# Score products in eight array tiles, half of the maxima's subtractions on GpSimd, and loads regrouped in an eight-core sandwich kernel

## The chip, the cores and the metric

The kernel runs as one program on the 8 cores of one Trainium2 chip. The metric is the device time of the slowest core in microseconds (us). Each core has TensorE (PE in the profile; its weight loads are PEld), VectorE (DVE), ScalarE (ACT), GpSimd (POOL) and SyncE (SP), which here only issues DMAs.

## The reference

The input is x of 4 x 1024 x 128. Four residual blocks follow, each with a layer norm before and after it: a delta-rule attention, a six-layer transformer with local attention, a causal attention and a mixture of experts. The change lies in the second. Cut to what matters, one of its six layers is

```python
q, k, v = heads(shift_tokens(x) @ Wqkv)          # 16 heads of 64
q = rotary(l2norm(q) * q_scale, scale);  k = rotary(l2norm(k) * k_scale, 1 / scale)
# windows of 32 tokens; each sees itself and the window before it (64 keys)
sim = einsum('bhwie,bhwje->bhwij', bq, bk2) * 8.0
attn = softmax(where(mask, -max, sim), -1)
x = einsum('bhwij,bhwje->bhwie', attn, bv2) @ Wo + x
xn = layernorm(shift_tokens(x)) * g + bln
a, gate = split(xn @ W1 + b1);  x = a * gelu(gate) @ W2 + b2 + x
```

## The kernel before

Cores 2b and 2b+1 work on sequence b. Stage a (the delta rule) runs to about 180 us, stage b (the six layers) from there to about 975 us, and stages c and d follow. Stage b is a software pipeline over S = 48 blocks of 128 tokens (8 per layer), taken two at a time. Every engine runs its own list, `pair(k)` for k in `PAIRS`, in program order; each entry names a block and a part, and an entry waits for its inputs by semaphores. The order within `pair` is written out by hand for each engine and is what the software pipeline consists of: a block's work is spread over several rounds of `pair`.

One block goes through these steps. `project` (L1249) makes q, k and v in 512-column banks `PQ`, with weights and inputs split in a high and a low part: three matmuls per bank. ACT squares q and k (`square`, L1445), DVE multiplies them with the rotary tables (`chunk`, L1678 and L1681) and sums the squares (`sum_sq`), POOL adds the two rotary parts (`add`, L1150) and multiplies by the reciprocal norms (`norm`, L1159), for which it waits on `rn`; the tables `tab` come from `scale_table` on POOL, from `svec` and `rot`. PE turns the results by head pairs into the banks `PT` (`turn_qk`, L1275) and ACT copies them out (`copy_q`, L1467; `copy_k`, L1481 and L1482).

`scores` (L1289) treats two heads at a time. `copy_q` writes the queries block-diagonally into `qTz`, whose other entries are zeros from a memset on POOL, and so needs two copies of 64 partitions for each half of the heads. A score product is then 128 rows by 64 stationary columns (32 queries of each of two heads) by 64 streamed key columns; it goes to one half of the array's columns, and the next one to the other half. One half of the heads fills one bank `PS[h]`. An fp32 product is recorded as two matmuls, which follow each other in the program on the same place of the array: 64 matmuls a block.

DVE adds the mask in the bank (`masks`, L1737), takes maxima (`maxima`, L1745) and subtracts them (`shift_out`, L1754) while it moves the scores to `Sm`; ACT exponentiates (`exps`); DVE sums (`sums`) and inverts; POOL multiplies (`p_norm`, L1185); PE turns (`turn_p`, L1301); ACT copies into `PTz` (`copy_p`, L1548). `pv` (L1319) multiplies by V, and by VS, a copy of V moved down by 32 tokens by two DMAs a block (`shift_v`, L1085, on SP). `out_proj` (L1333), `residual` and the feed-forward part (`ff_turn`, `ff_norm`, `ff_back`, `ff_up` L1373, `gelu`, `gate`, `ff_down` L1384, `ff_residual`) close the layer. The feed-forward part uses the banks `PS` too.

SP also loads the projection weights in pieces of 768 columns (`load_raw`, one DMA each), the scales of a layer (`load_scales`, 8 DMAs) and the output and feed-forward weights, biases and norm vectors of a layer (`load_out`, 14 DMAs in one go, after a wait for the layer before the last). SP's queue is in program order as well.

The two lists of PE and POOL of before begin like this:

```python
# PE:   scores(2 * k - 4, 1), v_proj(2 * k - 3, 1), qk_proj(2 * k - 2, 0), out_proj(2 * k - 6), ...
# POOL: p_norm(2 * k - 10, 1), scale_table(2 * k - 7), add(2 * k - 8, 3), norm(2 * k - 8, 0), ...
```

Of the kernel before, what the change touches and what calls it, by code (L numbers as in the profile page):

```python
# [93 lines left out]
def stage_a(nc, sem, XA, zero_ident, ident_dram, x_dram, Wv, Wg, Wb, Wo, x1_dram, own, split):  # L94
# [29 lines left out]
    with ExitStack() as ctx:  # L124
# [203 lines left out]
        def _(sp):  # L328
# [11 lines left out]
            for m in range(4):  # L340
                split.load_raw(sp, m)
                if m == 1:
                    split.load_scales(sp, 0)
# [541 lines left out]

class ProjectionWeights:
# [5 lines left out]
    def __init__(self, sb, sem, Wqkv, q_scale, k_scale):  # L892
        self.W, self.q_scale, self.k_scale = Wqkv, q_scale, k_scale
        QKV, self.DH = Wqkv.shape[2], q_scale.shape[1]
# [12 lines left out]
    def load_raw(self, sp, m):  # L907
        if m >= 2:
            sp.wait_ge(self.low_ready, m - 1)
        sp.dma_start(self.raw[:, m % 2, :], self.W[m // self.NWP, :, self.piece(m)[1]]).then_inc(self.raw_in[m % 2], 16)  # L910

    def load_scales(self, sp, l):
        DH = self.DH
        for t, (src, lo) in enumerate([(self.q_scale, 0), (self.q_scale, 1), (self.k_scale, 0), (self.k_scale, 1)]):
            for a in range(2):
                f = (a + lo) % 2
                sp.dma_start(self.svec[:, l % 2, t, a * DH // 2:(a + 1) * DH // 2],
                             src[l, f * DH // 2:(f + 1) * DH // 2].partition_broadcast(P)).then_inc(self.svec_in[l % 2], 16)

    def high(self, act, m):  # L920
        k, cols = self.piece(m)
        act.wait_ge(self.raw_in[m % 2], 16 * (m // 2 + 1))
# [9 lines left out]
def stage_b(nc, sem_of, XA, identf, Wqkv, q_scale, k_scale, Wo, ln_g, ln_b, W1, b1, W2, b2, rot_dram, mask_dram, split, front):  # L932
# [9 lines left out]
    DH = q_scale.shape[1]  # L942
# [21 lines left out]
    with ExitStack() as ctx:  # L964
# [15 lines left out]
        b1c = sb("b1c", [P, 2, 2 * len(FK)])  # L980
        gcol = sb("gcol", [P, 2])
        ghalf = sb("ghalf", [P, 2])
        bcol = sb("bcol", [P, 2])
        b2c = sb("b2c", [P, 2])
# [14 lines left out]
        qTz = sb("qTz", [P, NP, 4, 2, WIN])  # L999
# [11 lines left out]
        PTz = sb("PTz", [P, NP, 2, 2, 2, WIN])  # L1011
# [20 lines left out]
        clamped, logged, seeded, newton, rn_ready = (  # L1032
            sem("clamped"), sem("logged"), sem("seeded"), sem("newton"), sem("rn_ready"))
        summed, normed, qk_turned, qk_copied = sem("summed"), sem("normed"), sem("qk_turned"), sem("qk_copied")
        scored, masked, max_ready, ps_shifted, exped, p_summed, rinv_ready, p_normed = (
            sem("scored"), sem("masked"), sem("max_ready"), sem("ps_shifted"), sem("exped"), sem("p_summed"),
# [13 lines left out]
        FF_LOADS = 2 + 3 * len(FK) + 3  # L1050
        PAIRS = range(-8, S // 2 + 11)
# [11 lines left out]
        def _(sp):  # L1063
# [6 lines left out]
            def load_out(l):  # L1070
                k = l % 2
                sp.dma_start(wo[:, k, :, :], Wo[l].rearrange("(c p) n -> p c n", p=P)).then_inc(ff_in[k], 16)
                sp.dma_start(w1[:, k, :], W1[l]).then_inc(ff_in[k], 16)
                for c, n in enumerate(FK):
                    sp.dma_start(w2[0:n, k, c, :], W2[l, c * P:c * P + n, :]).then_inc(ff_in[k], 16)
                    for a in range(2):
                        sp.dma_start(b1c[0:n, k, 2 * c + a:2 * c + a + 1],
                                     b1[l:l + 1, a * FI + c * P:a * FI + c * P + n].rearrange("l p -> p l")).then_inc(ff_in[k], 16)
                for dst, src in ((gcol, ln_g), (bcol, ln_b), (b2c, b2)):
                    sp.dma_start(dst[:, k:k + 1], src[l:l + 1].rearrange("l p -> p l")).then_inc(ff_in[k], 16)  # L1080

            def shift_v(s):
                sp.wait_ge(v_copied, 2 * s + 2)
                if s >= 2:
                    sp.wait_ge(pv_mm, 2 * s - 2)  # L1085
# [1521 lines left out]
```

## Time and profile before

| | before |
|---|---|
| median of 3 runs | 1097.23 us (1097.09 to 1098.97) |
| profiled execution | 1098.67 us |
| its span, slowest core (core 4) | 1096.9 us (cores 1088.3 to 1096.9) |
| busy in the span: PE, PEld | 898.2 us (82%), 760.1 us (69%) |
| DVE, ACT, POOL | 941.8 (86%), 824.6 (75%), 785.3 (72%) |

Shares over the whole span mix stages. Stage b is read from windows within it; the engines' own timelines then give the time from the start of one instruction to the start of the next, which is what an instruction costs on an engine that doesn't wait. A recorded duration is longer than that, since the next instruction starts before the last one has written everything.

### The profile page before, as it was taken

How to read it: one execution, taken by the hardware profiler on the slowest of the kernel's cores; microseconds unless marked ns; L12 is line 12 of the kernel's file. 1: busy time of each engine (PE TensorE's matmuls, PEld its weight loads, DVE VectorE, ACT ScalarE, POOL GpSimd, SP SyncE). 2: the span in 40 equal slices, each digit the busy share in tenths (PEclk: the TensorE clock that was granted, in tenths of full speed). 3: DMA queues.
4: the chain of work that ended last, by engine and by line, in shares of the span. 5: the costliest groups of instructions: out<-in, count | busy, mean ns of one | idle time of the engine just before them, and what ended most of it. 6: DMA issues, size and time to landing. Idle time of an engine off the chain costs nothing. (4 is left out here: it accounts for less than half of the span.)

```text
span 1096.9 us, 28286 instructions; the slowest of 8 cores (1088.3 to 1096.9 us)
## 1 busy us (share of the span) xinstructions
PE 898.2 (82%) x10175; PEld 760.1 (69%) x10175; DVE 941.8 (86%) x2341; ACT 824.6 (75%) x1724; POOL 785.3 (72%) x763
## 2 busy tenths in 40 slices
PE   3243102799999999999999999999999999965496
PEld 2132001588888888888888888888888888844495
DVE  8997994899999999999999999999999999456634
ACT  4344233599999999999999999999999998734343
POOL 3975763799888889888888898888888887202200
PEclk8557555699999999999999999999999999968699
DMA  2001003231111131112212131111211101023000
GB/s 78 2 1 29 7 8 102 69 87 54 54 45 36 55 92 55 45 50 85 50 34 60 55 93 45 47 57 39 62 40 40 40 28 34 21 69 108 1 1 11
DMA packets 43758, 51.85 MB, mean 47 GB/s; under 512 B 17318, under 2 KB 32228, under 8 KB 43620
## 3 DMA queue, kind: packets, MB, share of 16 engines
q1 hardware_dynamic: 43620, 50.04, 16.2%
q8 instruction: 83, 1.36, 0.5%
q14 instruction: 55, 0.45, 0.2%
HBM read 24.07 MB, written 0.79 MB: 23 GB/s over the span
## 5 line engine op out<-in xcount | busy, mean ns | idle before, releaser
L1150 POOL TENSOR_TENSOR b_qk<-b_qk,b_m 128x512 f32<-128x512 f32 x192 | 246.5, 1284 | 24.5 <-DVE b_m L1681 23.8
L1159 POOL TENSOR_TENSOR b_qk<-b_qk,b_rn 128x512 f32<-128x512 f32 x192 | 198.5, 1045 | 62.1 <-DVE b_rn L1723 62.0
L1678 DVE TENSOR_TENSOR b_qk<-b_PQ,b_tab 128x512 f32<-128x512 f32 x192 | 130.1, 678 | 25.0 <-ACT b_sq L1445 23.6
L1681 DVE TENSOR_TENSOR b_m<-b_PQ,b_tab 128x512 f32<-128x512 f32 x192 | 130.4, 679 | 0.5 <-POOL b_qk L1150 0.5
L1689 DVE TENSOR_REDUCE b_ss<-b_sq 128x8 f32<-128x512 f32 x192 | 125.7, 674 | 0.9 <-ACT b_sq L1445 0.9
L1445 ACT ACTIVATE b_sq<-b_PQ 128x512 f32<-128x512 f32 x192 | 114.3, 596 | 13.8 <-PE b_PQ L1249 9.7
L1275 PE MATMUL b_PT<-zero_ident,b_qk 128*128 128x128 f32 x768 | 121.7, 281 | 1.2 <-POOL b_qk L1159 0.6
L1185 POOL TENSOR_TENSOR b_Sm<-b_Sm,b_rinv 128x512 f32<-128x512 f32 x96 | 100.3, 1045 | 20.4 <-DVE b_rinv L1770 20.4
L1548 ACT COPY b_PTz<-b_PT 64x512 f32<-64x512 f32 x192 | 110.8, 577 | 5.0 <-PE b_PT L1301 2.9
L1467 ACT COPY b_qTz<-b_PT 64x512 f32<-64x512 f32 x192 | 110.6, 576 | 2.0 <-PE b_PT L1275 0.3
L1289 PEld LDWEIGHTS b_PS<-b_kT,b_qTz 128*64 128x64 f32 x3072 | 95.4, 138 | 18.2 <-issue 15.7
L1289 PE MATMUL b_PS<-b_kT,b_qTz 128*64 128x64 f32 x3072 | 105.4, 224 | 1.0 <-ACT b_kT L1482 0.9
L1275 PEld LDWEIGHTS b_PT<-zero_ident,b_qk 128*128 128x128 f32 x768 | 88.6, 142 | 18.8 <-POOL b_qk L1159 1.7
L1319 PE MATMUL b_PO<-b_PTz,b_VS 128*64 128x64 f32 x1536 | 99.4, 228 | 0.0
L1333 PEld LDWEIGHTS b_PO<-b_OT,b_wo 128*128 128x128 f32 x768 | 93.1, 192 | 3.6 <-ACT b_OT L1559 0.4
L1319 PE MATMUL b_PO<-b_PTz,b_V 128*64 128x64 f32 x1536 | 94.8, 222 | 0.0
L1333 PE MATMUL b_PO<-b_OT,b_wo 128*128 128x128 f32 x768 | 93.6, 275 | 0.1
L1319 PEld LDWEIGHTS b_PO<-b_PTz,b_VS 128*64 128x64 f32 x1536 | 77.5, 137 | 20.7 <-issue 19.0
L1249 PE MATMUL b_PQ<-wh,b_xh 128*128 128x512 f32 x144 | 73.3, 509 | 15.2 <-POOL b_xl L1136 9.0
L1373 PE MATMUL b_PS<-b_xnT,b_w 128*128 128x256 f32 (+1 forms) x288 | 78.3, 398 | 0.7 <-issue 0.7
L1319 PEld LDWEIGHTS b_PO<-b_PTz,b_V 128*64 128x64 f32 x1536 | 78.0, 138 | 0.0
L1249 PE MATMUL b_PQ<-b_wh,b_xh 128*128 128x512 f32 x144 | 71.1, 494 | 0.0
(332 smaller groups left out, 2409.9 us busy)
## 6 DMA issues: line engine op xcount, KB each, us to landing
b_VS<-b_V SPq DMA_DIRECT2D x48, 384.0 KB, 3.5
raw<-in_L_ffn_Wqkv_dram SPq DMA_DIRECT2D x24, 384.0 KB, 4.9
b_VS<-b_V SPq DMA_DIRECT2D x48, 128.0 KB, 3.7
b_wo<-in_L_ffn_Wo_dram SPq DMA_DIRECT2D x6, 512.0 KB
d_w<-in_L_ffn_W_dram SPq DMA_DIRECT2D x2, 1024.0 KB, 9.0
b_w<-in_L_ffn_W_dram SPq DMA_DIRECT2D x6, 341.0 KB
a_X<-in_L_attn_x_dram SPq DMA_DIRECT2D x2, 512.0 KB, 5.3
b_rot<-in_rot_dram SPq DMA_DIRECT2D x1, 768.0 KB, 8.1
```

Of the source, the lines that this page charges most:

```text
L1150: pool.tensor_tensor(x, x, m2[:, c % 2, :], ALU.add).then_inc(summed, 1)
L1159: pool.tensor_tensor(x, x, rn[:, s % 2, 8 * c:8 * c + 8].unsqueeze(2).broadcast_to([P, 8, DH]), ALU.mult)\
L1249: mm = pe.matmul(bank[:, :], x[:, s // 2 % 2, t0:t0 + P], w[l % 2][:, col:col + 512], start=(n == 0), stop=(n == len(parts) - 1))
L1275: mm = pe.transpose(PT[g % 2][:, p * P:(p + 1) * P], qk[:, s % 2, (4 * g + p) * P:(4 * g + p + 1) * P], identf[:, :])
L1289: mm = pe.matmul(PS[h][HALF * i:HALF * i + HALF, P * p + HALF * u:P * p + HALF * u + HALF], qTz[:, 4 * h + p, w, :, :].rearrange("p a t -> ...
L1319: mm = pe.matmul(out[:, i], v, PTz[:, 4 * h + p, i, a, :, :].rearrange("p u t -> p (u t)"), start=True, stop=True)
L1333: mm = pe.matmul(PO[0][:, 0:P], wo[:, l % 2, p, :], OT[:, p, :], start=(p == 0), stop=(p == NP - 1))
L1445: act.activation(sq[:, c % 2, :], PQ[c % 2][:, :], ACT.Square).then_inc(squared, 1)
L1548: ins = act.copy(PTz[r, 4 * h:4 * h + 4, :, :, u, :].rearrange("p c i a t -> p (c i a) t"), PT[h][r, :].rearrange("p (c t) -> p c t", t=WIN))
L1678: dve.tensor_tensor(qk[:, s % 2, c * 512:(c + 1) * 512].rearrange("p (h d) -> p h d", d=DH), src, ctab, ALU.mult)
L1681: dve.tensor_tensor(m2[:, c % 2, :].rearrange("p (h a d) -> p h a d", a=2, d=DH // 2), swapped, stab, ALU.mult)\
L1689: dve.tensor_reduce(ss[:, 8 * c:8 * c + 8, 0], sq[:, c % 2, :].rearrange("p (h d) -> p h d", d=DH), AX.X, ALU.add)\
```

## The change

Scores: `copy_q` copies a half of the heads whole, in one copy of 128 partitions, into `qT`, without zeros; `qTz` and its memset go. A product is then one head: 64 rows (the head's own half of the partitions) by 32 stationary columns by 64 streamed columns, in one of eight tiles of the array of 64 rows by 32 columns. `scores(s)` issues all 64 products (128 recorded matmuls) of a block in one go, the heads of the lower partitions into `PS[0]`, those of the upper into `PS[1]`; consecutive products go to the eight tiles in turn. It waits for all four copies of q and k and for both banks.

Softmax: for `PS[0]` nothing changes. For `PS[1]`, `masks` writes to `Sm` instead of back to the bank, `maxima` reads `Sm`, and the subtraction is done by POOL in place (`shift`, new). `PTz` is laid out by bank, with both halves copied before `pv` starts.

Loads: the vectors of all layers come in one DMA (`LayerVectors`), the scales of a layer in one, the projection weights in halves of a piece, the output and feed-forward weights in 8 parts spread over half a layer, and V is moved by four DMAs a block, each after its own half of `copy_v`.

Orders: the lists of `pair` of all engines are written anew, and `PAIRS` is two rounds shorter.

```diff
-        PAIRS = range(-8, S // 2 + 11)
+        PAIRS = range(-7, S // 2 + 10)
...
-            def scores(s, h):
+            def scores(s):
...
-                pe.wait_ge(qk_copied, 4 * s + 3 + h)
-                take(PS[h], ps_shifted, 2 * s + h + 1)
-                for p in range(4):
+                pe.wait_ge(qk_copied, 4 * s + 4)
+                take(PS[0], ps_shifted, s + 1)
+                take(PS[1], masked, 2 * s + 2)
+                for c in range(4):
                     for u in range(2):
                         for i in range(2):
-                            w = 2 * u + i
-                            lo = WIN * w
-                            mm = pe.matmul(PS[h][HALF * i:HALF * i + HALF, P * p + HALF * u:P * p + HALF * u + HALF],
-                                           qTz[:, 4 * h + p, w, :, :].rearrange("p a t -> p (a t)"),
-                                           kT[:, 4 * h + p, s % NK, lo:lo + 2 * WIN], start=True, stop=True)
+                            for b in range(2):
+                                for a in range(2):
+                                    r, w, lo = slice(HALF * a, HALF * a + HALF), 2 * u + i, HALF * i + WIN * b
+                                    mm = pe.matmul(PS[a][lo:lo + WIN, P * c + HALF * u:P * c + HALF * u + HALF],
+                                                   qT[r, s % 2, 2 * c + b, WIN * w:WIN * w + WIN],
+                                                   kT[r, 2 * c + b, s % NK, WIN * w:WIN * w + 2 * WIN], start=True, stop=True)
...
+            def shift(s):
...
+                pool.wait_ge(max_ready, 2 * s + 2)
+                pool.tensor_tensor(x, x, mx[:, s % 2, 8:16].unsqueeze(2).broadcast_to([P, 8, HALF]), ALU.subtract)\
+                    .then_inc(sm_shifted, 1)
...
-                for a in range(2):
-                    r = slice(HALF * a, HALF * a + HALF)
-                    ins = act.copy(qTz[r, 4 * h:4 * h + 4, :, a, :].rearrange("p c w t -> p (c w) t"),
-                                   PT[h][r, :].rearrange("p (c t) -> p c t", t=WIN))
-                ins.then_inc(qk_copied, 1)
+                act.copy(qT[:, s % 2, 4 * h:4 * h + 4, :].rearrange("p c t -> p (c t)"), PT[h][:, :]).then_inc(qk_copied, 1)
...
-            pool.memset(qTz[:, :, :, :, :], 0.0).then_inc(zeroed, 1)
...
             for s in range(S):
-                shift_v(s)
                 l, m = s // NJ, s // 2 + 6
...
+                for a in range(2):
+                    shift_v(s, a)
+                    if a == 0 and m < NWP * DEPTH:
+                        split.load_raw(sp, m, s % 2)
+                    if a == 1 and later and s % NJ == 0:
+                        load_scales(l + 1)
+                    if later and s % NJ >= 4:
+                        load_out(l + 1, 2 * (s % NJ - 4) + a)
```

The new list of POOL, which the prediction speaks of, is, in order (the block is given against 2k): add -6/1, norm -7/2, add -6/2, shift -8, norm -7/3, scale_table, p_norm -8/0, add -6/3, p_norm -8/1, norm -6/0, -6/1, -6/2, add -5/0, norm -6/3, shift -7, add -5/1, -5/2, p_norm -7/0, x_low, p_norm -7/1, ff_norm, scale_table, norm -5/0, add -5/3, norm -5/1, add -4/0, w_low. On PE, `scores` stands twice in a round, and the eight parts of `pv` and `scores` together form five separate groups, where before they formed seven.

## Rows read from the trace of the kernel before

**Rows 1.** page of the slowest core: span, busy time, then the span in forty slices

```profile
span 1096.9 us, 28286 instructions; the slowest of 8 cores (1088.3 to 1096.9 us)
...
PE 898.2 (82%) x10175; PEld 760.1 (69%) x10175; DVE 941.8 (86%) x2341; ACT 824.6 (75%) x1724; POOL 785.3 (72%) x763
...
PE   3243102799999999999999999999999999965496
```

**Rows 2.** windows, core 4, steady stretch: busy us of each engine, clock, DMA share

```profile
300.00:331.00 31.00, 31.00 (x393) 26.51 (x392) 29.32 (x67) 29.02 (x60) 27.30 (x26) 1.00 0.18 49
...
sum 372.00, PE 372.00 PEld 318.20 DVE 351.83 ACT 348.74 POOL 327.60; mean PE 31.00 PEld 26.52 DVE 29.32 ACT 29.06 POOL 27.30
```

**Rows 3.** waits, core 4, 300 to 700 us: who waited for whom, us, times, longest

```profile
POOL b_qk L1159 <- DVE b_rn L1723: 36.3, 26, 2.2
...
ACT b_kT L1481 <- PE b_PT L1275: 9.6, 25, 0.6
...
DVE b_gg L1830 <- PE b_PS L1373: 8.3, 13, 0.6
```

**Rows 4.** timeline, core 4, engine PE: start us, length us, line, operation

```profile
402.83 1.03 PE L1373 MATMUL b_PS<-b_xnT,b_w 128*128 128x256 f32 x4
403.69 1.95 PE L1333 MATMUL b_PO<-b_OT,b_wo 128*128 128x128 f32 x16
405.48 0.60 PE L1275 MATMUL b_PT<-zero_ident,b_qk 128*128 128x128 f32 x4
...
420.35 0.60 PE L1301 MATMUL b_PT<-zero_ident,b_Sm 128*128 128x128 f32 x4
420.88 2.09 PE L1289 MATMUL b_PS<-b_kT,b_qTz 128*64 128x64 f32 x64
422.90 0.50 PE L1249 MATMUL b_PQ<-b_wh,b_xh 128*128 128x512 f32 x1
423.23 0.39 PE L1249 MATMUL b_PQ<-b_wl,b_xh 128*128 128x512 f32 x1
423.46 0.39 PE L1249 MATMUL b_PQ<-b_wh,b_xl 128*128 128x512 f32 x1
```

**Rows 5.** timeline, core 4, engine PE, 30 ns at a score group's head

```profile
420.88 0.28 PE L1289 MATMUL b_PS<-b_kT,b_qTz 128*64 128x64 f32 x2
```

**Rows 6.** timeline, core 4, engine ACT: query copies beside a full-width copy

```profile
402.71 1.16 ACT L1467 COPY b_qTz<-b_PT 64x512 f32<-64x512 f32 x2
403.89 0.60 ACT L1445 ACTIVATE b_sq<-b_PQ 128x512 f32<-128x512 f32 x1
...
408.18 0.59 ACT L1454 COPY b_V<-b_PQ 128x512 f32<-128x512 f32 x1
408.66 0.27 ACT L1495 ACTIVATE b_lnss<-b_nt 128x32 f32<-128x32 f32 x1
```

**Rows 7.** timeline, core 4, engine DVE: spacing around one subtraction of the maxima

```profile
418.15 0.68 DVE L1754 TENSOR_TENSOR b_Sm<-b_PS,b_mx 128x512 f32<-128x512 f32 x1
418.75 1.27 DVE L1689 TENSOR_REDUCE b_ss<-b_sq 128x8 f32<-128x512 f32 x2
```

**Rows 8.** timeline, core 4, engine POOL: two products by a broadcast, and their neighbours

```profile
415.00 2.04 POOL L1159 TENSOR_TENSOR b_qk<-b_qk,b_rn 128x512 f32<-128x512 f32 x2
417.00 1.29 POOL L1150 TENSOR_TENSOR b_qk<-b_qk,b_m 128x512 f32<-128x512 f32 x1
```

**Rows 9.** windows, core 4, the pipeline's first full stretch

```profile
219.00:250.00 31.00, 29.93 (x385) 25.39 (x384) 30.36 (x63) 28.32 (x58) 29.92 (x28) 0.96 0.34 98
```

**Rows 10.** waits of SP's queue, core 4, 300 to 700 us

```profile
SPq L1085 <- PE b_PO L1319: 311.4, 25, 17.2
```

**Rows 11.** timelines at the start of stage b: POOL, then SP

```profile
189.45 1.80 POOL L1226 MEMSET b_qTz<- 128x2048 f32 x1
191.75 1.41 POOL L1127 TENSOR_TENSOR b_tab<-b_rot,svec 128x256 f32<-128x256 f32 x2 [0.50 <-DMA b_mask<-in_mask_dram]
...
217.97 0.64 SPq L1086 DMA_DIRECT2D b_VS<-b_V  x1
```

More of the change, by code:

```diff
@@ L340, in _ @@
             for m in range(4):
-                split.load_raw(sp, m)
+                for part in range(2):
+                    split.load_raw(sp, m, part)
                 if m == 1:
@@ L1068, in load_scales, with load_out @@
                 split.load_scales(sp, l)
-            def load_out(l):
+            def load_out(l, part):
                 k = l % 2
[L1072 to L1080, printed above, removed]
@@ L1082, in shift_v @@
-            def shift_v(s):
-                sp.wait_ge(v_copied, 2 * s + 2)
-                if s >= 2:
+                if l >= 2 and part == 0:
+                    sp.wait_ge(wo_mm, NJ * (l - 1))
+                    sp.wait_ge(ff_added, NJ // 2 * (l - 1))
+                if part < 4:
+                    r = slice(part * NP // 4, (part + 1) * NP // 4)
+                    sp.dma_start(wo[:, k, r, :], Wo[l].rearrange("(c p) n -> p c n", p=P)[:, r]).then_inc(ff_in[k], 16)
+                elif part < 6:
+                    r = slice((part - 4) * FI, (part - 3) * FI)
+                    sp.dma_start(w1[:, k, r], W1[l, :, r]).then_inc(ff_in[k], 16)
+                else:
+                    for c in range(2) if part == 6 else range(2, len(FK)):
+                        n = FK[c]
+                        sp.dma_start(w2[0:n, k, c, :], W2[l, c * P:c * P + n, :]).then_inc(ff_in[k], 16)
@@ L1089, in _ @@
             sp.dma_start(rot[:, 0:2], rot_dram[:, 0:2]).then_inc(rot_in, 16)
             sp.dma_start(rot[:, 2:NJ], rot_dram[:, 2:NJ]).then_inc(tables_in, 16)
-            split.load_raw(sp, NWP)
-            split.load_raw(sp, NWP + 1)
+            for m in (NWP, NWP + 1):
+                for part in range(2):
+                    split.load_raw(sp, m, part)
             sp.dma_start(mask[:, :, :], mask_dram).then_inc(tables_in, 16)
-            load_out(0)
+            vectors.load(sp, tables_in)
@@ L1095, in _ @@
+            for part in range(8):
+                load_out(0, part)
             load_scales(1)
-            load_out(1)
+            for part in range(8):
+                load_out(1, part)
             front.load(sp, 0)
-            sp.wait_ge(zeroed, 8)
+            sp.wait_ge(zeroed, 7)
             for s in range(S):
-                shift_v(s)
                 l, m = s // NJ, s // 2 + 6
-                if s % 2 == 0 and m < NWP * DEPTH:
-                    split.load_raw(sp, m)
-                if 1 <= l < DEPTH - 1 and s % NJ == 0:
-                    load_scales(l + 1)
-                if 1 <= l < DEPTH - 1 and s % NJ == 4:
-                    sp.wait_ge(wo_mm, NJ * l)
-                    sp.wait_ge(ff_added, NJ // 2 * l)
-                    load_out(l + 1)
+                later = 1 <= l < DEPTH - 1
+                for a in range(2):
[6 more added lines that the diff above has]
+                        load_out(l + 1, 2 * (s % NJ - 4) + a)
@@ L2501, in _, with sandwich @@
             last_sum(1)
[L2504 to L2505 removed]
+def sandwich(nc, x, Wv, Wo, Wg, Wb, Wqkv, Wo2, W1, W2, w_q, w_k, w_v, gate, EW1, Eb1, EW2, Eb2,
+             ident, rot, mask, order, scales, layer_vectors, tri, pick, out):
     B, T, D = x.shape
```

379 lines of the change are left out of this document (202 added, 177 removed).

## The prediction

> **What bounds the kernel now.** I read the page first for the stages [rows 1]: PE is dense from the eighth slice (about 219 us) to about 950 us. This is stage b, and all that the change touches runs in it or just before it. Next the windows: cut into stretches of 31.0 us, stage b shows the same counts of instructions over and over (twelve such stretches from 300 to 672 us), so one round of the pipeline, two blocks, takes 31.0 us [rows 2]. There PE is busy all of the time at the full granted clock, DVE 29.32, ACT 29.06, POOL 27.30 us. From 219 to 950 us these are 731 / 31.0 = 23.6 rounds.
>
> Busy PE time is modelled and overlaps, so I add up what a round costs PE by the distance from start to start [rows 4]. 36 projection matmuls at 0.23 us: 8.3. 52 transposes at 0.11 (423 ns for four of them and the change to the next work): 5.7. 32 matmuls of `out_proj` at 0.112 (1.79 us for 16): 3.6. 18 of the feed-forward part at 0.215 (0.86 us for four): 3.9. Scores and `pv`, 128 matmuls each: the block of 64 takes 2.02 us; at one column a piece that is half of what the same rate gives them one after the other: `out_proj` needs 112 ns for 128 streamed columns, so 64 columns should take 56 ns and 64 such matmuls 3.6 us. Two halves of the array therefore run at the same time, and a product (two matmuls on one half) is done every 58 ns: 32 x 58 = 1.87 us a block. Twice that for scores and for `pv`: 7.5. The other 0.15 us of the 2.02, and the 0.09 by which the group starts later than a fifth transpose would, are what entering a group of another array shape costs: 0.24 us, seven groups: 1.7. Sum 8.3 + 5.7 + 3.6 + 3.9 + 7.5 + 1.7 = 30.7 of 31.0 us. PE sets the round. The waits agree: ACT and DVE wait for PE's banks, and POOL's 36.3 us of waiting (2.8 a round) stands before `norm`, where it has nothing else in its list [rows 3]. POOL loses 31.0 - 27.3 = 3.7 us a round in all, DVE 1.7, ACT 1.9.
>
> **The change, part by part, for one round.**
>
> PE: the score matmuls double from 128 to 256, each still streaming 64 columns. With the eight tiles all at work, each tile gets 8 products a block, at the two tiles' rate of today 2 x 58 ns each: 0.93 us a block, 1.9 a round instead of 3.7. Five groups instead of seven: -0.5. PE then needs 30.7 - 1.9 - 0.5 = 28.3. No row shows more than two tiles at once, so this is the open price; the bounds are 0.93 us a block and 64 x 58 ns = 3.74, which holds when a product gets its turn only every 58 ns, as now. I take 0.93: the head of a score group has two matmuls within 30 ns [rows 5]. Were matmuls started strictly in the program's order, these would be the two of one product on one half, which can't start within 30 ns when 64 columns take 56. So the second half's first matmul was started ahead of the first half's second one, and that is what eight tiles need. How far ahead it may reach is not shown.
>
> ACT: two copies of 64 partitions take 1.18 us from start to start with the next, a full-width copy 0.48 [rows 6]. Four pairs become four copies: -2.8, ACT needs 26.3.
>
> DVE: two of four subtractions go, at 0.60 us from start to start [rows 7]: -1.2, so 28.1. `masks` and `maxima` of the second bank keep their number and sizes; that they write to or read from `Sm` I cost at nothing, since `sum_sq`, which reads such a tile, stands at the same 0.6 [rows 7]; bounds -0.2 to +0.2, covered by DVE's 1.7 us of idle time.
>
> POOL: two subtractions of 128x512 by a broadcast, the form of `norm`: two took 2.00 us up to the next start [rows 8]. 27.3 + 2.0 = 29.3. POOL becomes the busiest engine. Behind each `shift` in POOL's list stand `norm` and, a little later, `p_norm`; `exps` of the second half and all that follows it waits for `shift`. A POOL op in front of it costs that chain 1.0 to 1.8 us, and the new list gives the softmax of a block a good half of a round, about as before.
>
> SP: four DMAs for V a block instead of two, the weights in more pieces. SP waits 311 us of 400 for `pv` of two blocks before [rows 10], so the issues are covered; no engine waits for VS in this stretch. `load_raw` can now hold up the second half of `shift_v` behind its wait for `low_ready`, as `w_low` has moved to the end of POOL's round; it ends about half a round before `pv` of that block needs VS. Cost 0, bounds 0 to 1 us. The waits for the layer before the last in `load_out` are for work that lies half a round back. The far smaller number of small loads matters at the start alone.
>
> Start: the memset of `qTz` (1.80 us) goes, but POOL then waits for the mask's transfer up to 191.75 anyway [rows 11]; SP's first move of V comes at 217.97 [rows 11], earlier after the change, before the first `pv` can run. Fill and drain I leave at nothing, bounds -3 to +3 us.
>
> **The sum.** The round falls from PE's 31.0 to what POOL needs. Bounds: 29.3 with no idle time; 29.3 / 0.965 = 30.4 at the density that POOL reached in the first full stretch, 29.92 of 31 [rows 9]. A tightest engine can do better than that in a settled round: PE has 30.7 of 31.0, which for POOL is 29.6. I take the middle, 30.0. Gain 1.0 x 23.6 = 23.6 us. Against the profiled execution (1098.67 us, 1.8 of it around the span) that is 1075; the median of the runs lies 1.4 us below the profiled one, so 1097.2 - 23.6 = 1073.6, put at 1074. The bound 29.3 gives 1057, 30.4 gives 1083.
>
> **Rivals.** (1) The tiles overlap half as well, four at a time: 1.87 us a block, PE 28.3 + 1.9 = 30.2, with its 0.3 of losses 30.5: -0.5 x 23.6, 1085. For it: nothing shows that the array starts matmuls that far out of order. (2) The score matmuls get dearer: other PE work is 30.7 - 3.7 - 0.5 = 26.5, plus 0.3; 256 matmuls bring the round over 31.0 from 16 ns each on, where now it is 29 on two halves. If each keeps its 29 ns, PE needs 26.5 + 7.5 + 0.3 = 34.3: +3.3 x 23.6 = 78, 1175. Against it stands the reading of [rows 5]; for it, that the two matmuls of a product still follow each other on one tile. The Trainium skill, "TensorE: Matmul & The Clock Gate", section "The mechanism" under Part 3, has matmuls start and end strictly in program order whatever their tile; by that rule this rival would hold, at its 1175. The head of the score group in [rows 5] disagrees with it. (3) POOL keeps its waits for `rn` and the others: 29.3 + 3.7 = 33.0, +2.0 x 23.6 = 47, 1144; it decides from 1.7 us of idle time a round. For it: 2.8 us of these waits are the time from the last `sum_sq` through ACT's seeds to DVE's `root`, and the new list still has `add` -6/3, one `p_norm`, then `norm` -6/0. Against it: POOL ran with 1.1 us of idle time in 31 where it was behind [rows 9], and it will be behind. (4) The gains on single engines meet a wait that the trace of before doesn't show, and the round stays at 31.0: 1097.
>
> **How the numbers follow.** Forecast 0.58, at 1057 to 1083. Rival (1) 0.13, at 1083 to 1095. Rival (2) 0.13, at 1120 to 1175. Rival (3) 0.10, at 1100 to 1144. Rival (4), no change, 0.06. Faster by over 0.2% (2.2 us, about what a measurement of this kernel can tell from no change): 0.58 + 0.13 = 0.71. Same 0.06. Slower 0.13 + 0.10 = 0.23. The forecast, (1), (4) and the near end of (3) hold 0.8, so the range goes from 1057 to 1108.
>
> **What would show it.** Right: rounds of about 30.0 us in the windows, POOL at 29 or more busy us of it and PE waiting for POOL; a score group of 128 matmuls in about 1.1 us with its entry; query copies half as many; DVE's subtractions at 48. Wrong in step PE: score groups of 2 us (rival 1) or near 4 us (rival 2), with PE still dense and all others waiting for it. Wrong in step POOL: rows of POOL waiting for `rn` of 2 us and more a round while PE has gaps. Durations of POOL's `shift` over 1.1 us, or a DMA among those who end a wait of PE, would show a cost that I put at nothing.

## The result, and the profile after

The changed kernel takes 1082.9 us (median, 1081.6 to 1085.8) against 1098.1 us of the kernel before on the same chip: ratio 0.9869, 95% interval 0.9853 to 0.9885, so by the ratio 14 us or 1.3% faster (the medians lie 15 us apart). 1074 was forecast. Ratios here and below are of executions in which neither die was held at a lower clock.

The page of the changed kernel (slowest core: span; busy time; PE in forty slices; the queues), which answers to [rows 1]:

```profile
span 1082.0 us, 34333 instructions; the slowest of 8 cores (1067.2 to 1082.0 us)
...
PE 863.2 (80%) x13247; PEld 730.0 (67%) x13247; DVE 921.7 (85%) x2293; ACT 758.7 (70%) x1628; POOL 827.9 (77%) x810
...
PE   2233011789999999999999999999999999766496
...
q8 instruction: 107, 1.75, 0.7%
```

ACT has lost 66 us and POOL has gained 43; PE has 30% more matmuls and less busy time. To see the rounds I take the tile view of `b_xl`: `x_low` runs once a round, and the view gives the number of its instructions, the duration of one (ns, least, median, most), and the starts of the first and the last. First the kernel before, 250 us to the end:

```profile
L1136 POOL TENSOR_TENSOR b_xl<-XA,b_xh x21: 722/734/756, 263.7 to 891.3; 128x256 fp32r<-128x256 f32 x21
```

That is (891.3 - 263.7) / 20 = **31.38 us** a round, not the 31.0 that the prediction read from equal counts [rows 2]. The same view of the changed kernel, over the same twenty rounds and over two of them (320 to 390 us):

```profile
L1154 POOL TENSOR_TENSOR b_xl<-XA,b_xh x21: 720/734/762, 264.3 to 877.7; 128x256 fp32r<-128x256 f32 x21
L1154 POOL TENSOR_TENSOR b_xl<-XA,b_xh x3: 729/732/762, 327.9 to 387.0; 128x256 fp32r<-128x256 f32 x3
```

The mean round is 30.67 us, 0.71 less than before; twenty rounds give 14.2 us, which is nearly the whole gain. But two of these rounds took 29.55 us each. The rounds are not alike any more: on this core they go 32.7, 30.9, 29.6, 29.5, 32.1, 31.5, 30.2, 29.6 us and so on. Twenty rounds of 29.55 us would have been 22 us shorter still. So there are two questions: what sets 29.55, and what makes the others longer.

Windows of the changed kernel (length, busy us and instructions of PE, PEld, DVE, ACT, POOL, granted clock, DMA share, GB/s), one undisturbed round and one stretch with a long one:

```profile
330.50:360.10 29.60, 29.55 (x524) 25.50 (x523) 28.76 (x65) 26.70 (x56) 29.43 (x29) 1.00 0.19 56
...
391.50:422.00 30.50, 28.39 (x506) 24.20 (x505) 26.37 (x61) 24.71 (x53) 27.78 (x27) 0.94 0.23 67
```

In the first, PE is dense again (29.55 of 29.60 us), and POOL is nearly so (29.43). In the second every engine has lost time, PE too, and the granted clock is 0.94. The timeline of PE shows an undisturbed score group, and then what happened in the second window (start us, length us, line, operation, count, in brackets the idle time before it):

```profile
327.77 1.48 PE L1319 MATMUL b_PS<-b_kT,b_qT 64*32 64x64 f32 x128
329.18 0.50 PE L1277 MATMUL b_PQ<-b_wh,b_xh 128*128 128x512 f32 x1
...
406.23 1.41 PE L1319 MATMUL b_PS<-b_kT,b_qT 64*32 64x64 f32 x121
409.62 0.31 PE L1319 MATMUL b_PS<-b_kT,b_qT 64*32 64x64 f32 x7 [1.98 <-issue]
...
411.81 0.78 PE L1277 MATMUL b_PQ<-b_wh,b_xh 128*128 128x512 f32 x1
412.38 0.63 PE L1277 MATMUL b_PQ<-b_wl,b_xh 128*128 128x512 f32 x1
```

An undisturbed group holds PE for 329.18 - 327.77 = **1.41 us**; the group of half as many matmuls before held it for 2.02 [rows 4]. At 406.23 the group stops after 121 matmuls, and nothing that the profile knows ("issue") is waited for during 2 us. From 411 us on the projection's matmuls start 0.57 us apart where 0.32 is usual. The granted clock is then 0.50, which is the lower of its two levels (1.2 GHz):

```profile
411.00:414.00 3.00, 3.00 (x12) 2.40 (x10) 3.00 (x6) 2.73 (x7) 1.38 (x3) 0.50 0.02 5
```

On this core the clock falls so behind four of the stops and nowhere else between 250 and 890 us; in the kernel before it does not fall there. The DMA view of 407.2 to 409.7 us (bytes a second in forty slices; then queue, packets, MB) has one single packet, at 407.3 us, on the queue that brings instructions:

```profile
GB/s 0 262 0 0 0 0 0 0 0 0 0 0 0 0 0 0 0 0 0 0 0 0 0 0 0 0 0 0 0 0 0 0 0 0 0 0 0 0 0 0
...
q8 instruction: 1, 0.02, 2.5%
```

By the page this queue moved 1.75 MB in 107 packets, 16 KB each, while PE ran 2 x 13247 loads and matmuls. The page of the kernel before has 2 x 10175 of these and

```profile
q8 instruction: 83, 1.36, 0.5%
```

so 24 packets more stand beside 6144 PE instructions more: 256 in each. A score group now has 128 loads and 128 matmuls, so it uses up a packet's worth in 1.4 us. Such stops, with 1.9 to 2.5 us of idle time, stand at blocks 5, 13, 23, 31 and 41 on all eight cores; on six of the cores one to three more, of 0.7 to 2.4 us, stand at blocks 15, 33, 34 or 42, as at block 15 here. A packet that comes during a group is not enough for a stop: on this core that happens in a dozen groups that run through as well. What shows the cause is the first experiment.

The waits of the changed kernel from 300 to 700 us (who waits for whom; us, times, longest), which answer to [rows 3], and below them those of SP's queue [rows 10]:

```profile
ACT b_sq L1473 <- PE b_PQ L1277: 28.1, 16, 2.5
PEld b_PS L1319 <- issue: 10.2, 17, 2.1
...
POOL b_Sm L1190 <- DVE b_mx L1776: 8.6, 7, 2.0
DVE b_PS L1767 <- PE b_PS L1319: 7.9, 10, 1.4
PE b_PS L1319 <- issue: 6.8, 4, 2.0
...
POOL b_xn L1202 <- DVE b_rn L1748: 2.6, 12, 0.2
```

```profile
SPq L1100 <- PE b_PO L1349: 140.0, 13, 12.6
SPq L926 <- POOL wl L939: 99.1, 8, 12.8
```

POOL's 36.3 us before `norm` are gone: what is left of waiting for `rn` is 2.6 us, in `ff_norm`. SP now spends its free time partly before `load_raw`. The groups of instructions behind the single terms, 300 to 700 us (count, busy us, mean ns):

```profile
L1491 ACT COPY b_qT<-b_PT 128x512 f32<-128x512 f32 x52 | 30.2, 581 | 0.0
L1785 DVE TENSOR_TENSOR b_Sm<-b_PS,b_mx 128x512 f32<-128x512 f32 x27 | 18.5, 686 | 0.5
L1190 POOL TENSOR_TENSOR b_Sm<-b_Sm,b_mx 128x512 f32<-128x512 f32 x26 | 27.2, 1046 | 8.8 <-DVE b_mx L1776 8.6
```

The copies of the queries are half as many at 581 ns each, DVE has half of the subtractions, POOL's take 1046 ns.

### The profile page after: what moved, and what is told of

Same layout as the page of the kernel before. It is cut to its first block and busy times, and to the rows that moved or that the text cites. A ratio compares the mean times of both kernels' runs of the same rounds, so it can differ in the third digit from the quotient of the medians.

```text
span 1082.0 us, 34333 instructions; the slowest of 8 cores (1067.2 to 1082.0 us)
## 1 busy us (share of the span) xinstructions
PE 863.2 (80%) x13247; PEld 730.0 (67%) x13247; DVE 921.7 (85%) x2293; ACT 758.7 (70%) x1628; POOL 827.9 (77%) x810
## 3 DMA queue, kind: packets, MB, share of 16 engines
q8 instruction: 107, 1.75, 0.7%
## 5 line engine op out<-in xcount | busy, mean ns | idle before, releaser
L1177 POOL TENSOR_TENSOR b_qk<-b_qk,b_rn 128x512 f32<-128x512 f32 x192 | 198.7, 1046 | 2.6 <-DVE b_rn L1748 2.6
L1714 DVE TENSOR_REDUCE b_ss<-b_sq 128x8 f32<-128x512 f32 x192 | 127.9, 677 | 9.2 <-ACT b_sq L1473 8.5
L1303 PE MATMUL b_PT<-zero_ident,b_qk 128*128 128x128 f32 x768 | 115.9, 280 | 2.8 <-POOL b_qk L1177 1.6
L1303 PEld LDWEIGHTS b_PT<-zero_ident,b_qk 128*128 128x128 f32 x768 | 93.6, 143 | 25.8 <-POOL b_qk L1177 4.4
L1212 POOL TENSOR_TENSOR b_Sm<-b_Sm,b_rinv 128x512 f32<-128x512 f32 x96 | 100.3, 1045 | 12.0 <-DVE b_rinv L1801 11.9
L1349 PE MATMUL b_PO<-b_PTz,b_VS 128*64 128x64 f32 x1536 | 97.0, 227 | 1.7 <-ACT b_PTz L1572 1.3
L1319 PE MATMUL b_PS<-b_kT,b_qT 64*32 64x64 f32 x6144 | 73.0, 225 | 12.7 <-issue 11.4
L1277 PE MATMUL b_PQ<-wh,b_xh 128*128 128x512 f32 x144 | 69.8, 485 | 16.1 <-POOL b_xl L1154 8.1
L1319 PEld LDWEIGHTS b_PS<-b_kT,b_qT 64*32 64x32 f32 x6144 | 64.2, 105 | 21.5 <-issue 17.4
L1403 PE MATMUL b_PS<-b_xnT,b_w 128*128 128x256 f32 (+1 forms) x288 | 73.6, 393 | 0.7 <-issue 0.7
L1277 PE MATMUL b_PQ<-b_wh,b_xh 128*128 128x512 f32 x144 | 67.6, 469 | 0.0
L1190 POOL TENSOR_TENSOR b_Sm<-b_Sm,b_mx 128x512 f32<-128x512 f32 x48 | 50.2, 1045 | 21.2 <-DVE b_mx L1776 20.9
```

The source lines that it names most:

```text
L1177: pool.tensor_tensor(x, x, rn[:, s % 2, 8 * c:8 * c + 8].unsqueeze(2).broadcast_to([P, 8, DH]), ALU.mult)\
L1277: mm = pe.matmul(bank[:, :], x[:, s // 2 % 2, t0:t0 + P], w[l % 2][:, col:col + 512], start=(n == 0), stop=(n == len(parts) - 1))
L1303: mm = pe.transpose(PT[g % 2][:, p * P:(p + 1) * P], qk[:, s % 2, (4 * g + p) * P:(4 * g + p + 1) * P], identf[:, :])
L1319: mm = pe.matmul(PS[a][lo:lo + WIN, P * c + HALF * u:P * c + HALF * u + HALF], qT[r, s % 2, 2 * c + b, WIN * w:WIN * w + WIN], kT[r, 2 * c ...
L1349: mm = pe.matmul(out[:, i], v, PTz[:, a, 2 * h + p // 2, i, p % 2, :, :].rearrange("p u t -> p (u t)"), start=True, stop=True)
L1714: dve.tensor_reduce(ss[:, 8 * c:8 * c + 8, 0], sq[:, c % 2, :].rearrange("p (h d) -> p h d", d=DH), AX.X, ALU.add)\
```

## The experiments

### The stops: is it the instruction stream?

**e2_phase.** 128 more instructions ahead of the loop of stage b; nothing in the loop changes, only where in the program each score group stands.

```diff
+            for n in range(32):
+                r = slice(HALF * (n % 2), HALF * (n % 2) + HALF)
+                pe.matmul(PT[0][r, 0:HALF], identf[:, 0:HALF], identf[:, 0:HALF], start=True, stop=True)
             for k in PAIRS:
                 pair(k)
```

> 32 small products into a bank that nobody uses yet, ahead of stage b's first projection where PE waits anyway: 128 more PE instructions, so all later ones stand half a chunk further in a stream of 256-instruction chunks. Theory A: the long gaps move to the score groups of blocks 9, 19, 27, 37 and 45 (first group of a round, beginning 15 to 40 instructions ahead of the place where the stream broke), and blocks 5, 13, 23, 31, 41 have none; time as the changed kernel, 1083 plus or minus 4 us. Rival B: the gaps stay at blocks 5, 13, 23, 31 and 41.

Ratio 0.9904 [0.9875, 0.9934]. The stops moved to blocks 9, 19, 27, 37 and 45, as was expected of them, and on every core there is none at the old places. One at block 47, of 1.9 to 2.4 us, and a short one in the first group (0.5 to 0.8 us) had not been expected. PE's timeline at block 9:

```profile
343.70 1.35 PE L1319 MATMUL b_PS<-b_kT,b_qT 64*32 64x64 f32 x113
347.23 0.34 PE L1319 MATMUL b_PS<-b_kT,b_qT 64*32 64x64 f32 x15 [2.18 <-issue]
```

So the stop hangs on the place in the program, not on the data, the weights' loads or the block: PE runs out of instructions. The Trainium skill, "Advanced Engine Details and Errata", section "ISA Cache", has instructions held in lines of 16 KB, 256 of them in a line; the packets of 16 KB agree. How many lines PE has ahead no run here shows.

**e1_split.** The group is issued in two halves with other PE work between them, so that it uses up the stream more slowly.

```diff
-            def scores(s):
+            def scores(s, part):
...
-                for c in range(4):
+                for c in range(2 * part, 2 * part + 2):
...
-                scores(2 * k - 3)
+                scores(2 * k - 3, 0)
                 turn_p(2 * k - 4, 1)
                 qk_proj(2 * k - 1, 2)
+                scores(2 * k - 3, 1)
...
-                scores(2 * k - 2)
+                scores(2 * k - 2, 0)
                 qk_proj(2 * k, 0)
                 v_proj(2 * k - 1, 1)
+                scores(2 * k - 2, 1)
```

> Each block's 128 score matmuls are issued in two parts of 64, with two to three pieces of other PE work between them. Theory A (PE's instruction stream runs dry: a score group is 256 instructions, loads and matmuls together, which PE uses up in 1.4 us, faster than the next chunk of 256 arrives): no gap over 1 us is left within score groups, undisturbed rounds stay at 29.6 us, the mean round falls from 30.5 to 29.8 or less, about 1068 us. Rival B (the gaps belong to these places in the layers, not to the rate at which instructions are used): gaps of 2 us stay in the same rounds, and two more changes of array shape cost PE 0.5 us a round: 1083 to 1090 us.

Ratio 1.0181 [1.0124, 1.0238]: slower. The stops of 2 us did go, but three to six of 0.5 to 1.2 us are left on each core, in parts of blocks 5, 13, 23, 31, 33 and 41; theory A had none over 1 us. And the rounds became 31.8 us, which neither theory had. The waits, 300 to 700 us:

```profile
DVE b_PS L1771 <- PE b_PS L1320: 29.6, 25, 1.9
```

DVE waits for the scores in every block, 1.2 us each time, where the changed kernel has 10 such waits with 7.9 us. By PE's timeline the second part now ends 1.5 to 1.8 us later than a whole group would, and the two cost PE 0.25 us more, 0.5 us a round. The most likely reading is that the softmax's chain has no room for the later end; no run separates this from the second entry into the tiles. A failed remedy, then, and it says nothing against the cause: split groups still stop in the same blocks, but for a shorter time.

**e9_phase_kept.** The group stays whole; seven times, 64 instructions (products of P and V, issued twice) shift the program so that no odd block's group lies at the bad place.

```diff
-                for p in range(4):
+                again = 4 if h == 1 and s in (3, 9, 17, 23, 29, 37, 43) else 0
+                for p in (*range(again), *range(4)):
```

> The products of P and V of the second half of blocks 3, 9, 17, 23, 29, 37 and 43 are issued twice (the same values into the same place): 64 more instructions on PE each time, so that no odd block's score group covers the places of the program at which the instruction stream ran dry. Theory A, the stops of 2.1 to 2.5 us in about every fifth score group and the rounds in which the kernel recovers from them make the mean round 30.67 us instead of 29.6: the stops go, nearly all rounds are 29.5 to 30.0 us, the seven repeats cost up to 0.95 us each where PE has no slack, and the time is 1059 to 1070 us. Rival B, the long rounds come from the clock or from loads and the stops only coincide with them: long rounds stay at the same places, and with the added work the time is 1083 to 1090 us.

Ratio **0.9733** [0.9704, 0.9762], about 1069 us: better than both kernels, with all that the reference asks for and some work done twice. The twenty rounds:

```profile
L1154 POOL TENSOR_TENSOR b_xl<-XA,b_xh x21: 721/738/752, 261.3 to 865.1; 128x256 fp32r<-128x256 f32 x21
```

and what is left of the score groups' waiting for instructions, 300 to 700 us, against 10.2 and 6.8 us in the changed kernel:

```profile
PEld b_PS L1319 <- issue: 2.6, 13, 0.3
```

30.19 us a round, 0.5 less; the undisturbed ones stay at 29.55, those with a repeat take 30.4 to 31.8. No score group stops any more on any core, but one stop of 2.0 to 2.2 us is left on all of them, right behind a group and in front of `turn_p`:

```profile
463.84 0.63 PE L1331 MATMUL b_PT<-zero_ident,b_Sm 128*128 128x128 f32 x4 [2.21 <-issue]
```

The round in which it lies, without a repeat, takes 31.9 us. So the stops and what follows them cost the change some 15 us or more ((0.9869 - 0.9733) x 1098).

### What sets an undisturbed round?

**e3_half_shift** was to take load from POOL by giving DVE the even blocks' subtraction, in place in SBUF.

```diff
-                shift(2 * k - 8)
...
+            def shift_in(s):
...
+                dve.tensor_tensor(x, x, mx[:, s % 2, 8:16].unsqueeze(2).broadcast_to([P, 8, HALF]), ALU.subtract)\
+                    .then_inc(sm_shifted, 1)
```

> Of the two subtractions that a round gives to POOL, the one for even blocks is done on DVE again (in place in SBUF). POOL needs 28.3 us a round instead of 29.3, DVE 28.7 instead of 28.1. Theory (POOL sets the undisturbed round of 29.6): undisturbed rounds fall to about 29.0, about 1072 us, gaps in score groups stay. Rival (a chain of waits through all engines sets the round): undisturbed rounds stay at 29.6 and POOL's idle time grows by 1 us, 1083 us.

Ratio 1.043 [1.0373, 1.0487]: inconclusive for POOL, since the price of the DVE instruction was wrong. DVE's groups, 300 to 700 us, with both inputs in SBUF and with one in PSUM:

```profile
L1794 DVE TENSOR_TENSOR b_Sm<-b_Sm,b_mx 128x512 f32<-128x512 f32 x12 | 40.8, 3401 | 0.4
...
L1784 DVE TENSOR_TENSOR b_Sm<-b_PS,b_mx 128x512 f32<-128x512 f32 x23 | 15.8, 686 | 0.4
```

The same subtraction takes 3.4 us on the average instead of 0.69. This mean mixes two cases: nine of the twelve took 3.7 to 4.7 us and three 0.7 to 0.8, all beside a busy POOL; what decides between them no run shows. The three rounds with the short ones took 30.1 to 31.2 us, so even there POOL's smaller load brought no round under 29.55.

**e8_no_pool_shift** leaves the subtraction of the second halves out and adds nothing.

```diff
-                shift(2 * k - 8)
...
-                shift(2 * k - 7)
...
-                act.wait_ge(sm_shifted if h else ps_shifted, s + 1)
+                act.wait_ge(*((max_ready, 2 * s + 2) if h else (ps_shifted, s + 1)))
```

> Leaves out the subtraction of the maxima in the second half of every block (the exponentials of that half take the masked scores as they are, and wait for the maxima instead); the two POOL instructions of a round at 1045 ns each go, nothing is added elsewhere. Theory A, POOL sets the undisturbed round of 29.6 us: it loses 2.1 us, and DVE, at 28.8 us with 0.3 to 0.6 us of its own waits, is next, so undisturbed rounds are 29.0 to 29.4 us and the time is 1068 to 1078 us (the stops of the instruction stream stay). Rival B, the chain from scores over masks to the exponentials or PE sets it: undisturbed rounds stay within 0.1 us of 29.6 and the time within 0.3% of the changed kernel's 1083 us.

Ratio 0.9835 [0.9804, 0.9867], whose interval overlaps that of the change. Two undisturbed rounds:

```profile
L1154 POOL TENSOR_TENSOR b_xl<-XA,b_xh x3: 736/736/739, 323.1 to 382.2; 128x256 fp32r<-128x256 f32 x3
```

and the window of the first:

```profile
323.10:352.60 29.50, 29.49 (x528) 25.40 (x530) 28.67 (x66) 26.57 (x56) 27.51 (x27) 1.00 0.19 56
```

29.55 us a round, as with the subtraction. Theory A fell: POOL, with 27.5 us now, does **not** set it alone. PE is still dense.

**e14_less_dve_full** relieves DVE as well, by leaving out the maxima that nobody uses any more.

```diff
-                maxima(2 * k - 4, 1)
...
-                maxima(2 * k - 3, 1)
```

> The changed kernel with all its score products, POOL's subtraction and the maxima of the second halves left out, so that POOL (27.5 us) and DVE (27.5 us) both stand two microseconds below an undisturbed round. Theory A, PE alone sets the undisturbed round once the others are away: it stays at 29.4 to 29.5 us with PE dense, the stops of the instruction stream stay, and the time is 1070 to 1080 us. Rival B, PE is dense only since it follows DVE and POOL: the undisturbed round falls to 29.0 us or less, and the time to 1055 to 1068 us.

Ratio 0.9847 [0.9814, 0.9881]. With POOL at 27.5 and DVE at 27.6 us the round is still (385.5 - 326.4) / 2 = 29.55 us, by the tile view:

```profile
L1154 POOL TENSOR_TENSOR b_xl<-XA,b_xh x3: 730/731/733, 326.4 to 385.5; 128x256 fp32r<-128x256 f32 x3
```

and PE still dense by the window:

```profile
326.40:355.90 29.50, 29.46 (x523) 25.47 (x523) 27.60 (x64) 26.49 (x56) 27.53 (x27) 1.00 0.18 56
```

**e11_half_scores** and **e12_half_no_shift** relieve PE: half of the score products are left out, in the second with POOL's subtraction too.

```diff
-                for c in range(4):
+                for c in range(4 if s < 2 else 2):
```

> Leaves out the products of every second pair of heads in the score groups from block 2 on (64 matmuls instead of 128 in a group; what stands in the other half of the banks is masked and exponentiated as before). POOL keeps its shift. From one matmul's start to the next, a score group of the changed kernel holds PE 1.41 us; half of it takes 0.7 us less, 1.4 us a round. Theory A, PE, dense in undisturbed rounds (29.55 busy of 29.6 us), sets them, with POOL at 29.4 us just below: the round falls to POOL's 29.4 to 29.5 us and PE shows 1 us of waits a round; the stops of the instruction stream are fewer, since a group is 128 instructions, so nearly all rounds are that long, and the time is 1055 to 1062 us. Rival B, PE is dense by its modelled ends alone and POOL or a chain of waits sets the round: undisturbed rounds stay at 29.6 us and the other long ones stay too, 1075 to 1083 us.

> Leaves out both: the products of every second pair of heads in the score groups from block 2 on, and POOL's subtraction of the maxima in the second halves. Leaving out the subtraction alone took 0.05 us from an undisturbed round. Theory A, after the change PE (29.55 us) and POOL (29.4 us) are within 0.2 us of each other, and DVE (28.75 us) is third: only with both relieved does the round fall, to DVE's 28.8 to 29.1 us, and the time is 1040 to 1050 us. Rival B, a chain of waits between the engines sets the round at 29.5 us whatever one engine's work is: rounds as in the run with half the scores alone, and the same time within 3 us.

Ratios 0.959 [0.956, 0.9621] and 0.9599 [0.9565, 0.9633], no difference between them. The twenty rounds (tile view) of the first, and of the second:

```profile
L1154 POOL TENSOR_TENSOR b_xl<-XA,b_xh x21: 720/744/790, 261.5 to 850.6; 128x256 fp32r<-128x256 f32 x21
```

```profile
L1154 POOL TENSOR_TENSOR b_xl<-XA,b_xh x21: 730/737/747, 262.5 to 851.7; 128x256 fp32r<-128x256 f32 x21
```

One window of each, in the same order:

```profile
320.50:350.00 29.50, 28.79 (x424) 23.95 (x402) 28.81 (x65) 26.97 (x56) 29.42 (x30) 1.00 0.18 56
```

```profile
350.80:380.30 29.50, 28.90 (x407) 24.07 (x414) 28.84 (x66) 26.93 (x56) 27.56 (x28) 1.00 0.16 51
```

All rounds are 29.46 us in both, without one long round: half a group doesn't outrun its instructions. PE now has gaps of 0.6 to 0.7 us, but the undisturbed round fell by 0.1 us only: something else stands right behind PE. It isn't POOL, which has 2 us to spare in the second; e12's expectation of 28.8 to 29.1 us failed there.

**e13_less_dve** is e12 without the unused maxima, which tests DVE.

> As the run with half the score products and no subtraction on POOL, and DVE relieved as well: the maxima of the second halves, which nothing uses any more, are left out, two DVE instructions of 674 to 679 ns a round. There the round stood at 29.46 us with PE at 28.8, POOL at 27.5 and DVE at 28.85 us of it. Theory A, DVE sets those 29.46 us with 0.6 us of waits of its own: the round falls by 0.6 to 1.3 us, to 28.2 to 28.9 us, where PE's 28.2 us are next, and the time is 1025 to 1041 us. Rival B, a chain through several engines sets them: the round stays at 29.4 us or more and the time at 1053 to 1058 us.

Ratio 0.9515 [0.9492, 0.9538]; the twenty rounds:

```profile
L1154 POOL TENSOR_TENSOR b_xl<-XA,b_xh x21: 724/731/735, 260.1 to 840.3; 128x256 fp32r<-128x256 f32 x21
```

and one window:

```profile
318.30:347.30 29.00, 28.61 (x397) 24.11 (x396) 27.57 (x64) 26.58 (x56) 27.60 (x28) 1.00 0.18 57
```

29.01 us, 0.45 less for 1.35 us of DVE's work. The time that followed, 1042 to 1045 us, is a little over the 1025 to 1041 expected, and the round a little over its 28.2 to 28.9, but the 29.46 us hung on DVE: on its sum of work or on a chain through the maxima, which were left out; the two were not separated. Against e14, this run has half of the score products less and nothing else: relieving PE is worth some 0.55 us (29.55 to 29.01) once the others are out of the way, while relieving the others alone is worth nothing (e14). So an undisturbed round of the changed kernel is set by PE at 29.55 us, with DVE's part at 29.46 just below; POOL's 29.43 busy us bind nothing. What sets the 29.01 us is open.

### Single parts of the change

**e4_tile_serial.** The same products, but eight in a row on each of the eight tiles instead of one on each in turn.

```diff
-                for c in range(4):
-                    for u in range(2):
-                        for i in range(2):
-                            for b in range(2):
-                                for a in range(2):
+                for i in range(2):
+                    for b in range(2):
+                        for a in range(2):
+                            for c in range(4):
+                                for u in range(2):
```

> The same 64 products a block, but in another order: eight in a row for the same array tile, then the next tile. Theory (PE starts matmuls ahead of blocked ones, but only some 32 of them ahead): at most two to three tiles work at a time, a score group takes 2.5 to 3.9 us instead of 1.4, PE needs 30.6 to 33.3 us a round, no gap from the instruction stream is left since it is used up slower: rounds of 31 to 33.5 us, 1090 to 1150 us. Rival (it looks ahead over the whole group): 1.4 us a group and no change, 1083 us.

Ratio 1.1575 [1.15, 1.165], and a score group on PE's timeline:

```profile
419.28 5.98 PE L1319 MATMUL b_PS<-b_kT,b_qT 64*32 64x64 f32 x128
```

5.98 / 128 = 47 ns a matmul instead of 1.41 / 128 = 11. That is more than the 2.5 to 3.9 us expected of the group, and the time, 1269 to 1273 us, more than the 1090 to 1150 expected: matmuls on other tiles are hardly ever started past those that wait for one tile. Eight tiles pay only where neighbours in the program stand on different tiles.

**e6_two_copies.** The query copies go back to two instructions of 64 partitions.

```diff
-                act.copy(qT[:, s % 2, 4 * h:4 * h + 4, :].rearrange("p c t -> p (c t)"), PT[h][:, :]).then_inc(qk_copied, 1)
+                for a in range(2):
+                    r = slice(HALF * a, HALF * a + HALF)
+                    ins = act.copy(qT[r, s % 2, 4 * h:4 * h + 4, :].rearrange("p c t -> p (c t)"), PT[h][r, :])
+                ins.then_inc(qk_copied, 1)
```

> The query copies alone go back to two instructions of 64 partitions each, so that ACT has 4 more copies in a round, 2.5 to 2.8 us more by the copies of the kernel before, some 29.4 us of a round in all. Theory A, ACT is off the path after the change and its saving bought nothing by itself: within 0.6% of the changed kernel, 1080 to 1090 us. Rival B, the freed time of ACT carries a good part of the gain, since ACT's copies stand between the turned queries and the scores: the round is 30.5 us or more without the stops, and the time 1095 to 1115 us.

Ratio 1.0307 [1.028, 1.0335]: slower than the kernel before; theory A fell. The window of an undisturbed round:

```profile
331.40:363.40 32.00, 30.20 (x524) 25.45 (x523) 29.05 (x66) 29.03 (x60) 29.54 (x29) 1.00 0.16 52
```

and the waits from 300 to 700 us:

```profile
ACT b_sq L1473 <- PE b_PQ L1277: 25.2, 13, 2.3
...
PEld b_PS L1319 <- ACT b_kT L1509: 8.0, 12, 0.7
PE b_PQ L1277 <- ACT b_V L1482: 7.7, 12, 0.8
...
PEld b_PO L1363 <- ACT b_OT L1586: 6.7, 8, 0.9
```

An undisturbed round is 32.0 us, 2.45 more, although ACT is busy for 29.0 us alone. Of its 3.0 us of free time about 1.9 lie in one place, before a `square` whose projection PE hasn't done; the rest of its list has little, so 2.3 us more of copies come out late at PE, which now waits for `b_kT`, `b_V` and `b_OT`. Which of these chains binds alone was not separated.

**e10_load_burst.** The next layer's weights are issued at one place again.

```diff
-                    if later and s % NJ >= 4:
-                        load_out(l + 1, 2 * (s % NJ - 4) + a)
+                    if later and s % NJ == 4 and a == 1:
+                        for part in range(8):
+                            load_out(l + 1, part)
```

> The next layer's eight pieces of weights are issued at one place again, in the fourth block of a layer, instead of two per block over four blocks. Theory A, the order of the loads is worth nothing here since no engine waits for them: within 0.3% of the changed kernel, 1080 to 1086 us. Rival B, the burst delays the copies of V queued behind it on SP's queue, PE waits for the shifted V in those blocks of the two layers concerned, and the time is 1087 to 1095 us.

Ratio 0.9876 [0.9852, 0.9901], as the change: the pieces are worth nothing here.

### All runs together

| Kernel | Ratio to before | Undisturbed round, us | Mean of twenty rounds, us |
|---|---|---|---|
| before | 1 | 31.4 | 31.38 |
| changed | 0.9869 | 29.55 | 30.67 |
| e2_phase, program moved by 128 instructions | 0.9904 | 29.6 | 30.68 |
| e1_split, score group in two parts | 1.0181 | 31.8 | 32.12 |
| **e9_phase_kept**, all stops but one avoided | **0.9733** | 29.55 | 30.19 |
| e3_half_shift, subtraction on DVE in SBUF | 1.043 | none | 33.92 |
| e8_no_pool_shift, POOL less | 0.9835 | 29.55 | 30.85 |
| e14_less_dve_full, POOL and DVE less | 0.9847 | 29.55 | 30.74 |
| e11_half_scores, PE less | 0.959 | 29.46 | 29.46 |
| e12_half_no_shift, PE and POOL less | 0.9599 | 29.46 | 29.46 |
| e13_less_dve, PE, POOL and DVE less | 0.9515 | 28.95 | 29.01 |
| e4_tile_serial, tile after tile | 1.1575 | 38.5 | 38.51 |
| e6_two_copies, old query copies | 1.0307 | 32.0 | 32.80 |
| e10_load_burst, weights in one burst | 0.9876 | 29.55 | 30.79 |

Rounds are from the tile view of the slowest core, the last start less the first over the rounds between.

## Why the prediction was right, and where it was wrong

The forecast lay 9 us below the measured 1083, which is just its upper bound with POOL's 30.4 us a round. But that it came so near is partly luck: it rests on two errors of opposite sign, and one step of the mechanism failed. The round before was read 0.38 us short (31.0 for 31.38), which over some 23 rounds hides 9 us of gain; the mean round after was put 0.67 us short (30.0 for 30.67), which claims 15 us too much.

- **The round of before: mis-sized.** It was read as 31.0 us; it was 31.38. A window of the round's true length shows PE dense there as well:

```profile
326.30:357.70 31.40, 31.40 (x397) 26.88 (x396) 29.71 (x67) 29.40 (x60) 27.62 (x27) 1.00 0.18 52
```

So the 0.7 us between the sum 30.7 and 31.4 were PE's work, and had to stay in PE's sum after the change. One place where the sum is short stands in [rows 4]: the first projection matmul of a group has 0.33 us to the next start, those behind it 0.23, and all 36 were put at 0.23; with nine or ten groups a round that is about 0.9 us.

- **PE "needs 28.3": wrong by 1.25 us.** It needs 29.55. 0.7 of it is that term. The score group with its entry is 1.41 us instead of 0.93 + 0.24 = 1.17: 0.5 for two. The saving by itself was of the right kind: eight tiles at work, 2.02 to 1.41 us a group for twice the matmuls, and rival (2) with the strict order in its place, at 3.7 us a group, is refuted by the same row; e4 shows how much of the strict order is left: the reach ahead is short.
- **"POOL becomes the busiest engine" and sets the round: this is the step that failed.** Its busy time was right (29.3 forecast, 29.43 measured, 1046 ns a `shift`), its waits for `rn` went as the forecast had it, against rival (3), but e8 and e14 show that without the 2 us nothing changes. PE stayed the bound (e14 against e13), DVE's part is next (e12 against e13). The round of 30.0 us came near the undisturbed 29.55 only since PE's true need lies close to POOL's.
- **ACT and DVE.** ACT was put at 26.3 us and is busy for 26.7, DVE at 28.1 and 28.8. The prediction let ACT's saving stand beside the path; e6 shows that without it the round would have been 32.0 us. Judging an engine by its sum over a round hides that its free time may lie in one place.
- **SP and the loads at nothing:** right by e10. `load_raw` does wait for `w_low`, as it was said; no engine waits for it.
- **What the sum lacked:** the instruction stream. Nothing in the trace of before shows a stop, and the change packs 256 instructions into 1.4 us. The stops and the rounds after them bring 29.55 to a mean of 30.67 us: 20 x 1.12 = 22 us. By e9 some 15 us come back, with the repeats and one stop still paid.
- **Rival (1),** 1085 us, comes nearest in time and is refuted in its mechanism: four tiles at once would have meant a group of 2.1 us.

## What to carry to other kernels

Read a round's length from the starts of an instruction that runs once in it, and check a claimed bound by leaving out work on that engine: POOL's 29.4 busy us of 29.6 bound nothing. When one engine's work is cut into many short instructions, count them: where several hundred are used up within a microsecond or two, the stream of instructions can become a bound of its own, at places that move with the program. And see where an engine's free time lies before its saving is called worthless.

## What the runs showed of the hardware

- PE's instructions came in packets of 16 KB, 256 loads and matmuls each. Groups of 256 that ran in 1.4 us stopped for 1.9 to 2.5 us at fixed places of the program (five on every core, and some more on single cores), and the places moved when 128 instructions were added in front. None of e11's groups of 128 instructions stopped; e1's parts of 128, two of them close together, did for 0.5 to 1.2 us.
- Behind four of the stops of the slowest core PE's granted clock was 0.50 (1.2 GHz), from 411 to 414 us in one case, after PE had been idle for 2 us; two matmuls of 512 columns then started 0.57 us apart instead of 0.32.
- Matmuls of 64 columns started 11 ns apart on the average when neighbours stood on eight different tiles, and 47 ns when eight products in a row stood on one.
- A DVE subtraction of 128x512 with both inputs in SBUF took 3.7 to 4.7 us in nine of twelve cases and 0.7 to 0.8 in three, all while POOL was busy; with one input in PSUM it took 0.69 us. The Trainium skill, "GPSIMD Engine Reference", section "1. Specifications", names contention of POOL with DVE instructions that have two SBUF inputs; the direction agrees, with 2.7 us more on the average here. No run takes POOL away from this instruction, so that the contention is the cause is not shown.
